# Attention score groups of three tiles in three banks each, in place of four and two

### What is the reference?

```python
q, k = l2_normalize(x_norm @ w_q), l2_normalize(x_norm @ w_k)      # per head
v = x @ w_v
align = einsum('bhqd,bhkd->bhqk', q, k)
resonance = 0.5 + 0.5 * tanh((align - 0.27) * 15)
fused = einsum('bhqk,bhkd->bhqd', resonance * gate_q * gate_k, v)
x = layernorm(x + fused @ w_o + b_o)
gate, y = fp4_linear(x, w_gate), fp4_linear(x, w_up)
x = layernorm(x + fp4_linear(silu(gate) * y, w_down))
```

### Which lines change?

The groups of a unit are forty of three tiles and four of two, in place of twenty pairs of four and two and four of two. The sets of banks are 0 to 2 and 3 to 5. A position's four heads now lie in two groups, except where they are of two. The positions that go as parts are chosen such that their four tiles lie side by side in one slot of the result buffer. Both tables of sums, the places of the feed-forward pieces and the calls that VectorE's splits follow are new.

```diff
-GROUPS = [4, 2] * 20 + [2, 2, 2, 2]
-BANK = (0, 4)
+GROUPS = [3] * 40 + [2, 2, 2, 2]
+BANK = (0, 3)
...
-CONV = (3, 6, 15, 18, 21, 24, 27)
+CONV = (3, 6, 14, 17, 20, 23, 26)
...
 SUMS = {
-    1: [(0, ALL)], 3: [(1, ALL), (2, LEFT)], 7: [(2, RIGHT)], 8: [(3, PARTS)],
-    10: [(4, ALL), (5, LEFT)], 11: [(5, RIGHT)], 12: [(6, PARTS), (7, RIGHT), (8, RIGHT)], 14: [(7, LEFT), (8, LEFT), (10, LEFT)],
-    15: [(11, LEFT)], 16: [(9, ALL), (11, RIGHT)], 18: [(10, RIGHT), (12, RIGHT), (13, LEFT)], 20: [(12, LEFT), (13, RIGHT)],
-    23: [(14, ALL), (15, PARTS), (16, LEFT)], 26: [(16, RIGHT), (17, ALL), (18, PARTS)], 28: [(19, ALL)], 30: [(20, ALL), (22, RIGHT)],
-    32: [(21, PARTS)], 34: [(22, LEFT), (23, LEFT)], 35: [(23, RIGHT), (26, RIGHT)], 37: [(24, PARTS), (25, ALL), (26, LEFT)],
-    38: [(28, LEFT)], 39: [(28, RIGHT)], 40: [(27, PARTS), (29, LEFT)], 42: [(30, ALL)],
-    43: [(29, RIGHT), (31, ALL)]
+    1: [(0, ALL)], 2: [(1, ALL)], 4: [(2, ALL)], 8: [(4, LEFT)],
+    9: [(3, PARTS), (5, RIGHT)], 10: [(4, RIGHT), (5, LEFT)], 12: [(7, LEFT)], 13: [(6, PARTS), (7, RIGHT)],
+    14: [(8, ALL)], 15: [(11, LEFT)], 16: [(9, LEFT), (10, ALL)], 17: [(9, RIGHT)],
+    18: [(11, RIGHT), (12, LEFT)], 19: [(13, LEFT)], 20: [(12, RIGHT), (13, RIGHT)], 23: [(14, PARTS), (15, ALL), (16, LEFT)],
+    26: [(16, RIGHT), (17, PARTS), (18, LEFT), (19, LEFT)], 27: [(18, RIGHT)], 29: [(21, RIGHT)], 30: [(19, RIGHT), (20, PARTS)],
+    31: [(22, LEFT)], 32: [(21, LEFT), (22, RIGHT)], 33: [(24, ALL)], 34: [(25, ALL)],
+    35: [(23, PARTS)], 37: [(27, LEFT)], 38: [(27, RIGHT), (28, LEFT)], 39: [(26, PARTS), (28, RIGHT)],
+    41: [(30, ALL)], 42: [(29, ALL)], 43: [(31, ALL)]
 }
...
+def place(at):
+    g = last_group(at * HG)
+    return g // 2, BANK[g % 2] + at * HG - FIRST[g], last_group(at * HG + HG - 1)
...
-CONVERT = {"turn_h": (3,), "add_h": (6,), "turn_x": (15,), "gate0": (18,), "gate1": (21,), "gate2": (24,), "gate3": (27,)}
+CONVERT = {"turn_h": (3,), "add_h": (6,), "turn_x": (14,), "gate0": (17,), "gate1": (20,), "gate2": (23, 26,)}
...
-BEGIN = {9: "P", 17: "X", 21: "G0", 24: "G1", 29: "G2", 33: "G3"}
-END = {1: "H0", 2: "H1", 4: "D0", 6: "D1"}
-GATE_ACT = {23: 0, 28: 1}
-EARLY = (1, 2, 4, 9, 33)
+BEGIN = {11: "P", 19: "X", 21: "G0", 24: "G1", 28: "G2", 36: "G3"}
+END = {0: "H0", 3: "H1", 5: "D0", 7: "D1"}
+GATE_ACT = {23: 0, 26: 1}
+EARLY = (5, 7, 19, 28, 36)
...
 def convert(u, at):
...
-                g, q = u % HG, last_group(at * HG)
-                r = res[:, (NGRP // 2 * g + q // 2) % RES_CYCS, 0:HG, :]
+                cyc, o, q = place(at)
+                r = res[:, (NGRP // 2 * (u % HG) + cyc) % RES_CYCS, o:o + HG, :]
```

More of the change, by code:

```diff
@@ L74 @@
 SUMS_FIRST = {
[L75 to L80, removed]
@@ L81 @@
-    31: [(20, LEFT), (22, RIGHT), (23, LEFT)], 32: [(23, RIGHT), (24, ALL)], 34: [(22, LEFT)], 35: [(25, ALL), (26, RIGHT)],
-    36: [(27, LEFT)], 37: [(26, LEFT), (27, RIGHT)], 38: [(28, RIGHT)], 39: [(29, LEFT)],
-    40: [(29, RIGHT)], 41: [(30, RIGHT)], 42: [(28, LEFT), (30, LEFT)], 43: [(31, ALL)]
+    1: [(0, ALL)], 2: [(1, LEFT)], 5: [(2, ALL)], 6: [(1, RIGHT), (4, RIGHT)],
+    7: [(4, LEFT), (5, RIGHT)], 8: [(3, RIGHT), (5, LEFT)], 9: [(3, LEFT), (6, RIGHT)], 10: [(7, RIGHT)],
+    11: [(8, LEFT)], 12: [(6, LEFT)], 13: [(7, LEFT)], 15: [(8, RIGHT), (11, LEFT)],
@@ new lines @@
+    16: [(9, ALL), (11, RIGHT)], 18: [(10, ALL)], 19: [(12, LEFT), (13, LEFT), (14, LEFT)], 21: [(12, RIGHT), (13, RIGHT), (15, RIGHT)],
+    22: [(14, RIGHT), (15, LEFT)], 23: [(17, RIGHT)], 24: [(17, LEFT)], 26: [(16, ALL), (18, LEFT)],
+    27: [(18, RIGHT)], 28: [(19, RIGHT), (20, LEFT)], 29: [(19, LEFT), (20, RIGHT)], 30: [(21, LEFT), (22, RIGHT)],
+    31: [(23, LEFT)], 32: [(21, RIGHT), (23, RIGHT)], 33: [(22, LEFT), (24, RIGHT)], 34: [(24, LEFT), (25, RIGHT)],
+    35: [(26, LEFT)], 36: [(25, LEFT), (26, RIGHT)], 37: [(27, ALL)], 38: [(28, ALL)],
@@ L84 @@
+    40: [(29, RIGHT)], 41: [(30, RIGHT)], 42: [(30, LEFT)], 43: [(29, LEFT), (31, ALL)]
 }
 SUMS = {
-    1: [(0, ALL)], 3: [(1, ALL), (2, LEFT)], 7: [(2, RIGHT)], 8: [(3, PARTS)],
-    10: [(4, ALL), (5, LEFT)], 11: [(5, RIGHT)], 12: [(6, PARTS), (7, RIGHT), (8, RIGHT)], 14: [(7, LEFT), (8, LEFT), (10, LEFT)],
-    15: [(11, LEFT)], 16: [(9, ALL), (11, RIGHT)], 18: [(10, RIGHT), (12, RIGHT), (13, LEFT)], 20: [(12, LEFT), (13, RIGHT)],
-    23: [(14, ALL), (15, PARTS), (16, LEFT)], 26: [(16, RIGHT), (17, ALL), (18, PARTS)], 28: [(19, ALL)], 30: [(20, ALL), (22, RIGHT)],
@@ L119 @@
 assert [p for g in sorted(SUMS) for p, q in SUMS[g] if q is PARTS] == list(CONV)
-assert all(FIRST[last_group(p * HG)] == p * HG and GROUPS[last_group(p * HG)] == HG for p in CONV)
-CONVERT = {"turn_h": (3,), "add_h": (6,), "turn_x": (15,), "gate0": (18,), "gate1": (21,), "gate2": (24,), "gate3": (27,)}
+def place(at):
+    g = last_group(at * HG)
+    return g // 2, BANK[g % 2] + at * HG - FIRST[g], last_group(at * HG + HG - 1)
+assert all(place(p)[1] + HG <= CYC and place(p)[2] // 2 == place(p)[0] for p in CONV)
+CONVERT = {"turn_h": (3,), "add_h": (6,), "turn_x": (14,), "gate0": (17,), "gate1": (20,), "gate2": (23, 26,)}
 FH = F // 2
-BEGIN = {9: "P", 17: "X", 21: "G0", 24: "G1", 29: "G2", 33: "G3"}
-END = {1: "H0", 2: "H1", 4: "D0", 6: "D1"}
-GATE_ACT = {23: 0, 28: 1}
-EARLY = (1, 2, 4, 9, 33)
+BEGIN = {11: "P", 19: "X", 21: "G0", 24: "G1", 28: "G2", 36: "G3"}
+END = {0: "H0", 3: "H1", 5: "D0", 7: "D1"}
+GATE_ACT = {23: 0, 26: 1}
+EARLY = (5, 7, 19, 28, 36)
 PREP = {3 + 4 * i: i for i in range(9)}
```

### What does the profiler show before the change?

How to read it: one execution, slowest core, us unless ns; L and a number is a source line. 1 busy time by engine, 2 the same in 40 slices (tenths; PEclk the granted TensorE clock), 3 DMA queues, 4 the chain that set the end, 5 groups by cost and what they waited for, 6 DMA issues and landing times.

```text
span 4188.4 us, 86959 instructions
## 1 busy us (share of the span) xinstructions
PE 3998.4 (95%) x36280; PEld 1420.3 (34%) x36280; DVE 2893.2 (69%) x4614; ACT 3967.1 (95%) x3287; POOL 281.9 (7%) x196
## 2 busy tenths in 40 slices
PE   7988999999999999999999999999999999999997
PEld 5652223333333333333333333333333333333333
DVE  6765047777777777777777777777777777777777
ACT  4668999999999999999999999999999999999993
POOL 2330000000000000000000000000000000000001
PEclk9999999999999999999999999999999999999999
DMA  3454334443344434443444334443444334443441
GB/s 113 130 153 85 73 74 88 76 84 81 80 81 83 83 75 89 76 85 78 83 79 84 82 78 83 81 83 76 88 76 83 82 79 82 83 83 72 91 76 38
DMA packets 285760, 350.79 MB, mean 84 GB/s; under 512 B 117313, under 2 KB 218561, under 8 KB 268737
## 3 DMA queue, kind: packets, MB, share of 16 engines
q1 hardware_dynamic: 285376, 345.37, 39.9%
HBM read 292.24 MB, written 52.95 MB: 82 GB/s over the span
## 4 chain that ended last, share of the span: by engine, by line
ACT 75%; PE 17%; DVE 4%; issue 3%; DMA 0%; SPq 0%; POOL 0%; POOLq 0%; ACTq 0%; DVEq 0%
ACT room L822 74%; PE ps L1440 8%; PE ps L1425 5%; PE ps L1451 2%; ACT vz L834 1%; DVE room L976 1%; PE ps L1380 1%; DVE st L930 0%; DVE xnT L966 0%; PE ps L1391 0%; PE ps L1372 0%; DVE sm L891 0%; DVE sm L892 0%; DVE sm L893 0%; PE ps L1375 0%
## 5 line engine op out<-in xcount | busy, mean ns | idle before, releaser
L822 ACT ACTIVATE room<-ps 128x1024 f32<-128x1024 f32 (+1 forms) x2816 | 3726.6, 1428 | 37.0 <-PE ps L1425 17.1
L1440 PE MATMUL ps<-room,vt 128*16 128x256 f32 (+1 forms) x20000 | 1643.1, 436 | 2.0 <-issue 2.0
L1425 PE MATMUL ps<-qs,room 64*128 64x512 f16 x8198 | 1358.8, 384 | 127.3 <-ACT room L822 109.1
L1069 DVE CAST r_hi<-room 128x2048 f16<-128x2048 f32 x420 | 515.9, 1228 | 432.5 <-ACT room L822 426.5
L1425 PEld LDWEIGHTS ps<-qs,room 64*128 64x128 f16 x8198 | 293.2, 93 | 1349.7 <-ACT room L822 970.3
L1440 PEld LDWEIGHTS ps<-room,vt 128*16 128x16 f32 x20000 | 447.8, 96 | 810.3 <-issue 625.9
L1071 DVE TENSOR_TENSOR xnT<-room,r_hi 128x2048 f16<-128x2048 f32 x210 | 481.9, 2295 | 7.2
L1071 DVE TENSOR_TENSOR xT<-room,r_hi 128x2048 f16<-128x2048 f32 x210 | 481.5, 2293 | 7.2
L707 POOL TENSOR_TENSOR m_x<-m_x,bo 128x256 f32<-128x256 f32 x60 | 112.0, 1867 | 3541.8 <-DMA m_x<-in_L_attn_x_dram 3541.8
L1477 PE MATMUL ps<-wguT,m_xqT 128*128 128x352 f32 x960 | 348.2, 485 | 0.0
L1477 PEld LDWEIGHTS ps<-wguT,m_xqT 128*128 128x128 f32 x960 | 162.6, 189 | 117.0 <-issue 66.2
(11 more groups left out here) (187 smaller groups left out, 2654.9 us busy)
## 6 DMA issues: line engine op xcount, KB each, us to landing
room<-k_parts SPq DMA_DIRECT2D x520, 256.0 KB, 4.4
vt<-v_gated SPq DMA_DIRECT2D x260, 256.0 KB, 2.7
qs<-q_parts SPq DMA_DIRECT2D x520, 32.0 KB, 4.0
gqb<-q_gates SPq DMA_DIRECT2D x256, 64.0 KB, 2.1
fused_t<-fs SPq DMA_DIRECT2D x512, 32.0 KB, 1.7
vht<-v_parts SPq DMA_DIRECT2D x65, 224.0 KB, 2.5
room<-in_L_attn_x_dram SPq DMA_DIRECT2D x16, 512.0 KB, 4.5
v_gated<-vz SPq DMA_DIRECT2D x64, 128.0 KB, 2.2
```

The costliest lines, as they stand in the source:

```text
L822: act.activation(res[:, c, o:o + m, :], ps[:, o:o + m, :], ACT.Sigmoid, scale=2 * SHARP / QK_UP ** 2, bias=-2 * SHARP * THRESH).then_inc(b ...
L1069: dve.tensor_copy(r_hi[:, c % 2], r).then_inc(b_hi, 1)
L1425: ins = pe.matmul(ps[:, BANK[n % 2] + i, :], ks[o:o + HROWS, par, h // 2, kt * P:(kt + 1) * P], qs[o:o + HROWS, par, h // 2, :], start=Tru ...
L1440: ins = pe.matmul(ps[32 * h:32 * h + w, SUM_BANK, cols], v, r, start=at == 0, stop=at == KT - 1, skip_group_check=True)
```

### How long did it take before?

| | |
|---|---|
| time, median of 3 runs | 4188.07 us (4187.77 to 4191.89) |
| the profiled execution's own time | 4190.16 us |
| span of the profile | 4188.4 us |
| TensorE (PE) busy | 3998.4 us, 95% |
| ScalarE (ACT) busy | 3967.1 us, 95% |
| VectorE (DVE) busy | 2893.2 us, 69% |
| chain that ended last: ACT / PE | 75% / 17% |
| granted TensorE clock, mean | 0.994 |

### What did the forecast say?

TensorE was to become the limit, with ScalarE waiting for scores: 4.3 us more score work less 1.7 us of waits made 2.6 us a unit, about 165 us over 64 units, so 4350 us, range 4235 to 4400.

### Did it help?

The edit cost 3.2% of the run time.

The changed kernel takes 4320.44 us (median, 4319.04 to 4326.13), the one before 4188.98 us beside it: ratio 1.0317, 95% interval 1.0304 to 1.033. It is 131 us slower, 2.05 us for each of the 64 units.

What follows compares the result with a forecast made beforehand.

Steps and rivals of the forecast that it cites:

- ScalarE's work would stay the same: ScalarE's sigmoids in each unit: two of three tiles take 2931 ns, as four plus two do; a unit keeps 44 sigmoids.
- Six tiles in four steps instead of three, 4.3 us a unit: TensorE's score matmuls: a group of three costs a pair plus a lone matmul, 0.21 us x 20 more each unit.
- The switches between scores and sums would stay near 44 each way: TensorE in each unit: the number of changes between score matmuls and sums stays near 44 each way.
- 1.7 us of waits a unit would be used up: TensorE's idle time at score matmuls, put at 1.5 or 1.9 us a unit, offsets 1.7 us of the added work.
- The sum: Each of 64 units grows by 4.3 - 1.7 = 2.6 us to 61.6 us, about 165 us in all.
- The other side: Lone matmul hides beside following work, even rhythm cuts ScalarE's gaps, some 1 us a unit: 4130 us; faster by over 0.2%: 0.14.

### Why was the prediction right?

**The main cause.** Two score matmuls run at once, one on rows 0 to 63 and one on rows 64 to 127, and a run of them takes 0.21 us for each matmul on its fuller half. A group of three holds two on one half, so it takes as long as four (0.60 us). TensorE had almost nothing in hand, and the extra steps make it the limit: busy 1000 us in 1000 after the change, 974 before, with 91% of the chain that ended last on TensorE, which had 17%. Leaving out the third score matmul in every second group of the changed kernel, with all tables and sigmoids kept, gives 4163.19 us; in all groups, 4131.85 us, against 4320.44. Adding a fourth on the idle half costs 26 us only. And the kernel before, with as many matmuls but three of each four on one half, takes 4433.43 us against 4188.41 beside it. A smaller part of the loss is the new tables, whose further stretches of sums take 0.7 us a unit, while 2.1 us a unit of TensorE's waits absorbed much of both.

**ScalarE's work would stay the same: right.** A sigmoid of three tiles takes 1455 ns, where 1465 was read off the line through two and four. Two of three tiles are 2910 ns, one of four and one of two 2931, and from start to start, back to back, six tiles take 2.66 us either way.

**Six tiles in four steps instead of three, 4.3 us a unit: right in kind, too large.** A step is two score matmuls at once, 0.21 us. The trace has 81 steps a unit after against 64 before, so 17 and not 20, or 3.6 us, and with one more run of scores (40 against 39, counting those that a wait cuts in two) 3.8 us more of score work. Three times a unit two groups of three follow each other at once; their lone matmuls then lie on different halves and pair up (0.83 us for six), which the sum had not allowed for.

**The switches between scores and sums would stay near 44 each way: wrong, by a small amount.** TensorE leaves the scores for other work 40 times a unit after and 34 times before, and the new tables cut the fp32 sums into 31 stretches where there were 24, which costs 0.68 us, about 0.1 each. In the kernel before, 8, 16 and 24 sums of 256 columns hold TensorE for 0.56, 0.99 and 1.42 us from start to next start: 0.43 for each eight and 0.13 for each stretch, whatever its length. The Trainium skill's page TensorEngine Tiling (Array Packing), section Key Properties, says that a change of tiling mode drains TensorE. The trace agrees as far as each stretch has such a fixed cost; that it is a drain, no run here shows.

**1.7 us of waits a unit would be used up: right in kind, somewhat too small.** The score runs of a unit held 2.34 us of waits, of which 2.1 came back. (Of the two estimates behind the 1.7, the idle time of the matmuls gives 1.5 and that of the weight loads, worked out again, 2.0 and not 1.9.) That isn't a matter of course. In the kernel before with three of four matmuls on one half, which adds 20 steps or 4.3 us, a unit grew by 3.85 us, since TensorE went on waiting (23.4 us in 1000, 25.8 before): the scores of four tiles have to fit beside a sigmoid of two, and ScalarE waits 43.0 us in 1000 ahead of sigmoids of four tiles and not at all ahead of those of two. So it was likely the even rhythm that let the changed kernel use its waits; no run separates that from the new tables.

**The sum.** 3.8 more of score work + 0.7 of sums - 2.1 of waits - 0.2 of all else = 2.2 us a unit, against 2.6 predicted. The whole kernel grew by 131 us and 162 were predicted: the forecast of 4350 us was 30 us too high, in its range of 4235 to 4400. The mis-sized terms partly cancelled, which was luck: 0.5 us too much for scores, 0.7 too little for stretches of sums, 0.4 too little for waits used up, and 0.2 of all else that was not in the sum. A later unit grew by 2.16 us and the time by 2.05 for each of 64: the first four units, which have a table of their own, grew by 1.3 us together, not by 4 x 2.16.

**The other side.** It was said that the lone matmul might hide and that the even rhythm would then be worth some 1 us a unit, for 4130 us. The first half is false. The second may be true in part: with the third score matmul left out in every second group, so that a pair of groups takes three steps as before, the changed kernel takes 4163.19 us, 26 us less than the kernel before or 0.4 us a unit, though its tables differ too. With two score matmuls in every larger group, so that ScalarE is the limit, groups of three take 4131.85 us and groups of four and two 4153.77; but there most pairs of groups take 2.66 us in both, and the 22 us, 0.3 us a unit, are one sigmoid at the end of a unit that starts 0.33 us late with four and two. What the rhythm alone is worth stays open. The third matmuls of every second group cost 157 us, several times as much as any of this.

### What carries over to other kernels?

Where matmuls share the array by halves of its rows, count the matmuls on the fuller half of each run; regroup only in numbers that leave the halves even, or let odd groups follow each other at once. When two engines are both above 95% busy, cost a change on both: one that evens the rhythm of the first can fail on a fifth of a microsecond more on the second in every other group. Idle time of an engine can be used only if the deadlines allow it: 2.1 of 2.34 us a unit came back with groups of three, and about 0.4 with three of four matmuls on one half, where 4.3 us of steps made a unit 3.85 us longer.

### What was not expected of the hardware?

The order of the matmuls in a run had next to no effect. With the four score matmuls of a group issued on rows 0, 0, 64, 64 in place of 0, 64, 0, 64, the four still took 0.61 us, two of them started together, and the kernel took 4195.95 us, 0.18% more than before; starting strictly one behind the other, with one half idle at either end, they would need three steps (0.82 us, as measured with three on one half). The Trainium skill, page TensorE: Matmul & The Clock Gate (Part 3: Packing small matmuls), says "MATMULs are pc-monotone in start AND end"; for matmuls that wait for the same half this does not fit the 0.61 us, and the measurement decides. The records don't say which half a matmul lies on, so which two of the four start together, and what brings one forward, this trace does not tell.
